# A graph network kernel: the message pass with four groups instead of two in each pass of three engines' loops

**Profiler page.** The page is one execution under the profiler, slowest core; times in us unless marked ns, Lnnn a source line. Parts: engine busy times, 40 slices in busy tenths (PEclk is TensorE's granted clock), DMA queues, the critical chain, the costliest instruction groups (busy, mean ns, idle before and its releaser), DMA issues. The chain is left out here.

```text
span 17793.9 us, 257667 instructions
## 1 busy us (share of the span) xinstructions
PE 10810.9 (61%) x55629; PEld 8587.6 (48%) x55629; DVE 10635.2 (60%) x39352; ACT 2575.9 (14%) x6436; POOL 12705.5 (71%) x13124
## 2 busy tenths in 40 slices
PE   3444354799999259999677774444446777644444
PEld 1111110677777235555566664333336666633333
DVE  7666797899999776666444446444444444344444
ACT  0000000444444124444100000000000000000000
POOL 4777767666666777777777777777746777667775
PEclk7555555999999679999755556555555555555555
DMA  3111110233333212222422224222232222322224
GB/s 119 37 37 37 43 38 29 83 94 94 94 94 93 36 43 52 52 52 52 61 52 52 52 52 81 52 52 52 52 59 60 52 52 52 47 62 52 52 52 70
DMA packets 912575, 1045.38 MB, mean 59 GB/s; under 512 B 451104, under 2 KB 720296, under 8 KB 909602
## 3 DMA queue, kind: packets, MB, share of 16 engines
q0 software_dynamic: 446464, 793.91, 19.9%
q1 hardware_dynamic: 463586, 242.56, 4.9%
q10 hardware_dynamic: 2240, 6.40, 0.1%
HBM read 909.11 MB, written 132.86 MB: 59 GB/s over the span
## 5 line engine op out<-in xcount | busy, mean ns | idle before, releaser
L1525 DVE TENSOR_TENSOR acc<-acc,pair 128x128 f32 (+1 forms) x9984 | 3286.7, 329 | 5131.5 <-PE pair L973 3572.5
L973 PE MATMUL pair<-work 128*128 128x128 f32 x16640 | 3901.2, 408 | 4016.0 <-DMA work<-h_rows,idx 1932.3
L670 POOL DMA_INDIRECT work<-h_rows,idx x4992 | 4770.7, 956 | 1580.7 <-issue 1282.1
L973 PEld LDWEIGHTS pair<-work 128*128 128x128 f32 x16640 | 3364.8, 300 | 4367.8 <-issue 3797.2
L656 POOL DMA_INDIRECT work<-tab_p,idx x1664 | 1656.4, 995 | 811.0 <-issue 460.3
L670 POOL DMA_INDIRECT work<-l3a_rows,idx x1664 | 1579.6, 949 | 754.3 <-issue 391.1
L636 POOL DMA_INDIRECT rec_d<-work,small x1568 | 1530.1, 976 | 682.1 <-issue 662.9
L670 POOL DMA_INDIRECT work<-l3b_rows,idx x1664 | 1581.2, 950 | 595.1 <-issue 389.3
L1514 DVE TENSOR_SCALAR work<-consts,loc 128x128 f32<-128x128 f32 x6656 | 1486.5, 298 | 686.6 <-DVE acc L1525 685.1
L1009 PE MATMUL pair<-work,rel 128*128 128x512 bf16 x4992 | 1152.1, 381 | 0.0
L1111 PE MATMUL pair<-w1b,work 128*128 128x256 f32 x3328 | 1008.8, 385 | 54.7 <-DVE work L1639 34.6
(11 more groups left out here) (258 smaller groups left out, 14224.7 us busy)
## 6 DMA issues: line engine op xcount, KB each, us to landing
work<-h_rows,idx POOLq DMA_INDIRECT x4992, 2.6
rec_d<-acc SPq DMA_DIRECT2D x8, 3762.0 KB, 46.2
acc<-rec_d SPq DMA_DIRECT2D x13, 2304.0 KB
work<-rec_d SPq DMA_DIRECT2D x208, 144.0 KB, 2.4
work<-tab_p,idx POOLq DMA_INDIRECT x1664, 3.0
work<-l3a_rows,idx POOLq DMA_INDIRECT x1664, 2.5
work<-l3b_rows,idx POOLq DMA_INDIRECT x1664, 2.5
rec_d<-work,small POOLq DMA_INDIRECT x1568
```

The lines of the kernel that those rows point to most:

```text
L670: pool.indirect_dma_start(out=ring_128[:, slot, :], out_offset=None, in_=TABLES[n][:, :], in_offset=bass.IndirectOffsetOnAxis(ap=idx[:, t: ...
L973: last = mm(pair[h][:, at + c * P:at + (c + 1) * P], ring_128[:, slot + c, :], cols(sel_p[s], c), start=True, stop=True)
L1525: return v.tensor_tensor(dst, dst, srcv, ALU.add)
```

**Timings so far.**

| what | value |
|---|---|
| median of 3 runs (17,724.06 to 17,779.02) | 17,775.23 us |
| the profiled execution | 17,795.68 us |
| its span | 17,793.9 us |
| message pass, about 3,187 to 5,850 us of the span | 2,663 us |
| in it busy: PE / DVE / ACT / POOL | 2,412.53 / 2,481.42 / 1,246.93 / 1,828.19 us |
| instruction queue (q14), packets in 3,187 to 5,850 us | 23 |
| instruction queue (q14), packets in 1,300 to 2,000 us, the ranking loop | 44 |

**Task.**

```python
msg_in = jnp.concatenate([x[row], edge_attr], axis=-1)
h = msg_in @ W1 + b1
h = jax.nn.gelu(_layernorm(h, g1, be1), approximate=False)
msg = h @ W2 + b2
agg = jax.ops.segment_sum(msg, col, num_segments=x.shape[0])
```

**Patch.** In each of the three loops one pass does what two passes did: `in_pairs(body)` calls the body for `2*j` and `2*j + 1`, the number of passes goes from TT/2 = 104 to TT/4 = 52, and the chain's links for a pass double. The peeled first and last passes double as well. Everything else stays.

```diff
-assert ... and TT % 2 == 0
+assert ... and TT % 4 == 0
...
+        def in_pairs(body):
+
+            def both(j):
+                body(2 * j)
+                body(2 * j + 1)
+            return both
...
-            loop(act, TT // 2, tile16, peel_first=True, peel_last=True)
+            loop(act, TT // 4, in_pairs(tile16), peel_first=True, peel_last=True)
...
-            loop(pe, TT // 2, tile16, peel_first=True, peel_last=True)
+            loop(pe, TT // 4, in_pairs(tile16), peel_first=True, peel_last=True)
...
-            ch.run(TT // 2, tile16, 4 * 10, peel_first=True, peel_last=True)
+            ch.run(TT // 4, in_pairs(tile16), 2 * 4 * 10, peel_first=True, peel_last=True)
```

More of the change, by code:

```diff
@@ L41 @@
 SLOPE = 11.0 / 48.0
-assert NB % B == 0 and NT % 2 == 0 and LAST % W == 0 and LAST > 0 and CT % 2 == 0 and TT % 2 == 0
+assert NB % B == 0 and NT % 2 == 0 and LAST % W == 0 and LAST > 0 and CT % 2 == 0 and TT % 4 == 0
 assert T >= (E + NB * (P - 1)) // P + 1 and ROWS - T >= (P * C - E) // P + 2
```

**After the run.** The kernel now needs 0.96% more time.

The changed kernel takes 17,938.89 us (median of 4 runs, 17,910.83 to 17,947.25) against 17,775.83 us before: 163 us more, a ratio of 1.0096, 95% interval 1.0074 to 1.0117. It is slower, by more than the 99 us that the forecast's sum gave, and outside its range.

What follows compares the result with a forecast made beforehand. VectorE was taken to bound the message pass; 52 doubled passes at 52.97 us against 51.06 gave +99 us, a little less if fetches overlap. Predicted: 17,865 us, range 17,735 to 17,925.

Steps and rivals of the forecast that it cites:

- the forecast's sum: VectorE's message pass: 52.97 us a doubled pass against 51.06 for two before, 52 x 1.9 = +99 us.
- Where the change acts and who sets the pace: Only the message pass, 2,660 us, changes; VectorE sets the pace, busy 467.7 of 500 us, while ScalarE and GpSimd have slack.
- The gain: VectorE's message-pass loop: 52 of 104 boundaries removed at 0.59 us each, 31 us; if the doubled body stays resident, about 17,745 us.
- The cost: VectorE's doubled message-pass body is fetched anew each pass, with a 2.9 us stall like the ranking loop's.
- the size of the cost of a refetched pass: VectorE's message pass: 8 x 6.235 + 2.9 + 0.19 = 52.97 us, against 2 x 25.53 = 51.06.
- after-effects: VectorE's message pass: 0.19 us added once to each doubled pass, besides the 2.9 us stall.
- fetches that overlap with other work: VectorE's message pass: the loss would be a little less than +99 us if code fetches partly overlap.
- The count of instructions: VectorE's message-pass body: roughly 270 instructions a pass before, 540 after, counted from the source.

**Why the prediction was right in kind and too small in size.**

**Where the change acts and who sets the pace: right.** The forecast said that VectorE paces the message pass and the other two engines gain nothing from fewer boundaries. With four groups in TensorE's and ScalarE's loops alone the kernel took 17,797.3 us against 17,795.5 before, with four groups in VectorE's loop alone 17,968.4, which is the whole loss.

**The gain: right.** The forecast priced a boundary of VectorE's loop at 0.59 us, 31 us for 52 of them. With one group in a pass, 103 boundaries more, the kernel took 57.8 us longer, 0.56 us each. That gain is part of the measured sum, under a larger cost.

**The cost and the main cause of the outcome: right in mechanism.** The doubled body of VectorE's loop is no longer in the engine's instruction memory when it branches back, and is fetched anew in each pass. In the changed kernel VectorE stands 49 times for 169.6 us with no releaser, 3.46 us each, and the instruction queue moves 322 packets of 8 KB in the message pass instead of 25. That code fetch is the cause, and not some other price of a long pass, is shown by a loop of three groups: it took 17,808.3 us (before: 17,795.5) with 26 packets, and the same instructions moved by 60 places took 17,997.6 us (before: 17,751.2) with 358 packets and 64 stalls of 3.3 us.

**The step that failed: the size of the cost of a refetched pass.** The forecast took 2.9 us of stall from the ranking loop and 0.19 us of after-effects, 1.9 us a pass more than two passes before and 99 us in all. Measured were 161.4 us for 52 passes, 3.1 us each. The stall itself was a little longer, 3.46 us: the idle time before the scaling grew by 169.6 + 87.8 - 138.5 = 118.9 us, where the forecast's terms give 52 x (8 x 0.24 + 2.9 - 2 x (0.64 + 3 x 0.24)) = 109. The term that was far too small is the after-effects: the forecast had 0.19 us once a pass, which two passes before have twice, and so 10 us less of them than before; measured were 161.4 - 118.9 = 42.5 us more.

These after-effects are a second stall where the next piece of code is late, 8.6 us in all, and TensorE's clock. After 3.01 us of idleness TensorE ran three pairs of matmuls at about half speed (1.19 and 1.06 us instead of 0.59), and VectorE's waits for the squares rose from 10.3 to 29.5 us. Between the first stall and the last these waits stand only in passes in which the granted clock fell behind the stall: 0.66 us in the mean of 32 passes, none in the 16 others. So 118.9 + 8.6 + 19.2 = 147 of the 161 us are placed. Counted by whole passes the clock costs 26 us (51.19 against 50.39 us, 32 times); the rest, 8 to 15 us, isn't placed. The forecast even rounded down for fetches that overlap with other work; the stalls measured were longer than its 2.9 us, not shorter. The ranking loop could lend the kind of the stall, but it didn't show what a stall sets off in a loop in which three engines wait for each other.

**The count of instructions: wrong, and lucky.** The forecast counted 540 instructions in the doubled body. The compiled program has 410, and the body was lost all the same. A sentence beside the count named the Trainium skill ("Runtime: NRT & Kernel Launch", Instruction fetch mechanics), where the instruction memory of most engines has 512 instructions in two blocks of 256. The 540 would be too many for it anywhere; by the same rule 410 instructions stay if they lie in two blocks and are lost if they touch a third. The measurement differs from it in the size of a fetch: VectorE's code came in single packets of 8 KB, and packets of 16 KB only on another queue. Whether its rule for what stays holds isn't settled.

Bodies of 106 and 206 instructions stayed, 410 were lost at two places 56 instructions apart, and 314 cost 12.7 or 246.4 us at two places 60 apart. One account that fits all six is a finer unit. In the changed kernel two packets that are fetched while the body runs on come 38.5 - 22.9 = 15.6 us apart, and 410 instructions take 54.35 - 3.44 = 50.9 us, so a packet stands for some 126 instructions. The Trainium skill's figure of 64 bytes for an instruction ("Perfetto Trace Analysis", Per-instruction lifecycle) makes 128 of 8 KB, and the trace agrees. If code is fetched one such packet ahead and displaces the oldest of four, a body that touches three stays and one that touches four loses its start, although four would just fit. 206 instructions touch at most three, 410 at least four, and 314 three or four by their place. But two blocks of 256 give the same six outcomes if the bodies lie 128 instructions further on than they were placed, and the traces don't tell these two places apart. So the finer unit is a reading that fits, not one that was shown.

**What to carry to other kernels.**

Unrolling a loop further on the engine that sets the pace can save some half a microsecond per boundary as long as its code stays resident (at most: three groups in a pass saved nothing that could be measured), and here it cost over three per pass once the code didn't stay. Count the compiled instructions of the body, waits and register arithmetic included, before doubling it, and look at the instruction queue's packets afterwards. On engines that wait for others, fewer boundaries brought nothing, and longer bodies cost nothing as long as they weren't fetched anew. A body near the limit can be fast or slow by its mere place, so an unrelated edit ahead of the loop can move it over the edge: where a small edit changes a far stage, look for "issue" stalls once a pass.

**What the runs showed of the hardware that was not expected.**

- A loop body of 314 instructions cost nothing that could be measured at one place (+12.7 us) and +246.4 us over 68 passes at another, 60 instructions further on; one of 410 was lost at both places tried, 56 instructions apart.
- Resident, a boundary of VectorE's loop costs 0.56 us (57.8 us for 103 more), of which about 0.4 us is idle time before the first instruction; not resident, VectorE stands 3.3 to 3.5 us in the mean, and the code comes in 5 or 6 packets of 8 KB for each pass. A second instruction queue (q8) carries packets of 16 KB.
- A stall of 3 us on VectorE can cost more than itself: after 3.01 us of idleness TensorE's granted clock was 0.62 in the mean of 4 us, and pairs of its matmuls took up to 1.19 instead of 0.59 us. It fell behind 32 of 48 stalls, and without the next stall those passes took 0.80 us longer than the others.
